# A Mamba2 layer with gated FFN: the product for the running state in two parts and three passes, behind the projection

## What was changed

`xds` and `bT` get a high and a low part in float32r. ACT copies `xds` to `xds_hi`; POOL subtracts it from `xds` into `xds_lo`; DVE copies the transposed B to the high part and subtracts for the low part. `xds_hi` lies in the room of `y` and `xds_lo` in that of `xds`. The product is three float32r passes for each half of 512 columns. On PE it moves from behind stretch 2 to behind the output projection of the chunk before (with q = 1: behind stretch 3 and ahead of the sum of squares). On DVE the update of `prev` moves behind `add_out` (with q = 1: behind the scaling of the output weights), and the write of `y` waits for the product.

```diff
--- before.py
+++ after.py
@@ -74,9 +74,9 @@
         E = sb("E", [P, 2, HG, P])
         ecsb = sb("ecsb", [P, XT, P])
         xdt = sb("xdt", [P, HG, HD])
-        xds = sb("xds", [P, HG, HD])
+        xds_lo, xds = sb_shared(("xds_lo", [P, HG, HD], F32R), ("xds", [P, HG, HD], F32))
         xD = sb("xD", [P, XT, P])
-        y = sb("y", [P, XT, P])
+        xds_hi, y = sb_shared(("xds_hi", [P, HG, HD], F32R), ("y", [P, XT, P], F32))
         prev = sb("prev", [P, HG, HD])
         cacc = sb("cacc", [P, 2, S])
         gst = sb("gst", [P, 2, S_CS, CPB, HG])
@@ -85,7 +85,7 @@
         chp = sb("chp", [P, 2, 2, XT])
         ident = sb("ident", [P, P])
         triu = sb("triu", [P, P])
-        bT = sb("bT", [P, P])
+        bT_room, bT = sb_shared(("bT_room", [P, 2, P], F32), ("bT", [P, 2, P], F32R))
         red = sb("red", [P, P])
         small = sb("small", [P, 8])
         bst = sb("bst", [P, 1, 6])
@@ -115,6 +115,7 @@
         csT = E[:, 0, 0:HALF, :]
         ecsT = E[:, 0, HALF:HG, :]
         dt = E[:, 1, 0:HALF, :].rearrange("p j l -> p (j l)")
+        last = bT_room[:, 0, :]
         bias_row, neg_row = xD[:, 0, :], xD[:, 1, :]
 
 
@@ -164,9 +165,12 @@
         xt_mm = sem("xt_mm")
         xdt_done = sem("xdt_done")
         xds_done = sem("xds_done")
+        xh_done = sem("xh_done")
+        xl_done = sem("xl_done")
         xd_done = sem("xd_done")
         cb_mm = sem("cb_mm")
         cb_out = sem("cb_out")
+        bt_hi = sem("bt_hi")
         bt_out = sem("bt_out")
         cs_done = sem("cs_done")
         yoff_mm = sem("yoff_mm")
@@ -392,7 +396,7 @@
             for i in range(1, NW):
                 load_piece(i)
             sp.dma_start(triu[:, :], tri).then_inc(const_in, 16)
-            sp.dma_start(bT[:, :], last_row).then_inc(const_in, 16)
+            sp.dma_start(last, last_row).then_inc(const_in, 16)
             sp.dma_start(ident[:, :], identity).then_inc(const_in, 16)
             load_cpar(0)
             load_chan(0)
@@ -531,6 +535,11 @@
                 pool.tensor_tensor(xds[:, :, :], xdt[:, :, :], heads(gst[:, u % 2, S_DEC, q, :]), ALU.mult
                                    ).then_inc(xds_done, 1)
 
+            def decayed_x_rest(n):
+                pool.wait_ge(xh_done, kS(n) + 1)
+                pool.tensor_tensor(xds_lo[:, :, :], xds[:, :, :], xds_hi[:, :, :].bitcast(F32), ALU.subtract
+                                   ).then_inc(xl_done, 1)
+
             def decayed_state(n):
                 u, q = divmod(n, CPB)
                 pool.wait_ge(yoff_mm, kO(n) + 1)
@@ -578,7 +587,11 @@
                     decayed_state(n)
                 if n:
                     y_rest(n - 1)
-                for job in j[1] + j[2]:
+                for job in j[1]:
+                    split_after(job)
+                if q < CPB - 1:
+                    decayed_x_rest(n)
+                for job in j[2]:
                     split_after(job)
                 if n:
                     rs(n - 1)
@@ -687,6 +700,14 @@
 
             def y_square(n):
                 act.activation(tview(pB), y[:, :, :], ACT.Square, scale=GC ** -0.5).then_inc(sq_done, 1)
+
+            def decayed_x_rounded(n):
+
+                act.wait_ge(xds_done, kS(n) + 1)
+                if n:
+                    act.wait_ge(y_lo, n)
+                    act.wait_ge(sq_done, n)
+                act.activation(xds_hi[:, :, :], xds[:, :, :], ACT.Copy).then_inc(xh_done, 1)
 
             def rectified(n, h):
                 ev = E[:, n % 2, h * HALF:(h + 1) * HALF, :]
@@ -746,6 +767,8 @@
                     scale_wo(u, XT // 2, XT)
                 flush()
                 evacuate(j[1])
+                if q < CPB - 1:
+                    decayed_x_rounded(n)
                 evacuate(j[2])
                 if n + 1 < NS:
                     rectified(n + 1, 0)
@@ -842,6 +865,7 @@
                 if n:
                     dve.wait_ge(sq_done, n)
                     dve.wait_ge(y_lo, n)
+                dve.wait_ge(st_mm, kS(n + 1))
                 dve.tensor_tensor(y[:, :, :], tview(pB), sg[:, u % 2, :, q * P:(q + 1) * P], ALU.mult
                                   ).then_inc(y_done, 1)
 
@@ -851,7 +875,10 @@
                 dve.tensor_tensor(cbm, cb_ps, triu[:, :], ALU.mult).then_inc(cb_out, 1)
                 dve.wait_ge(st_mm, kS(n))
                 if q < CPB - 1:
-                    dve.tensor_copy(bT[:, :], bt_ps).then_inc(bt_out, 1)
+                    dve.tensor_copy(bT[:, 0, :], bt_ps).then_inc(bt_hi, 1)
+                    dve.wait_ge(bt_hi, kS(n) + 1)
+                    dve.tensor_tensor(bT[:, 1, :], bt_ps, bT[:, 0, :].bitcast(F32), ALU.subtract
+                                      ).then_inc(bt_out, 1)
 
             def group_sums(u):
 
@@ -1002,17 +1029,18 @@
                         group_sums(u + 1)
                     exponents(n + 1, 0)
                 evacuate(j[2])
-                if q < CPB - 1:
-                    state(n)
                 if n + 1 < NS:
                     exponents(n + 1, 1)
                 if q == 1:
                     scale_wo(u, 0, XT)
+                    state(n)
                 if n:
                     mean_square(n - 1)
                 scores(n)
                 if n:
                     add_out(n - 1)
+                if q < CPB - 1 and q != 1:
+                    state(n)
                 if CPB * (G - 1) < n <= CPB * G:
                     dve.wait_ge(acc_done, n)
                     layernorms(n - 1 - CPB * (G - 1))
@@ -1166,6 +1194,21 @@
                         mm = pe.transpose(pA[:, r * 512 + t * HD:r * 512 + (t + 1) * HD],
                                           xc[rows_of, u % 2, t, q * P:(q + 1) * P], ident[rows_of, rows_of])
                 mm.then_inc(xt_mm, 1)
+
+            def chunk_state(n):
+                pe.wait_ge(xh_done, kS(n) + 1)
+                pe.wait_ge(bt_out, kS(n) + 1)
+                pe.wait_ge(xl_done, kS(n) + 1)
+                if n % CPB:
+                    pe.wait_ge(yo_done, kO(n) + 1)
+                else:
+                    pe.wait_ge(xdt_done, n + 1)
+                for h in range(2):
+                    for x, v in ((xds_hi, 0), (xds_hi, 1), (xds_lo, 0)):
+                        mm = pe.matmul(pA[:, h * 512:(h + 1) * 512], bT[:, v, :],
+                                       x[:, h * HALF:(h + 1) * HALF, :].rearrange("p a b -> p (a b)"),
+                                       start=(x is xds_hi and v == 0), stop=(x is xds_lo))
+                mm.then_inc(st_mm, 1)
 
             for h in range(2):
                 pe.wait_ge(hid_in[h], 16)
@@ -1185,7 +1228,7 @@
             run(before[XT:XT + 1])
             pe.wait_ge(pre_dve, 10)
             for c in range(2):
-                mm = pe.matmul(pB[:, c * 512:(c + 1) * 512], bT[:, :], csf[:, c * 512:(c + 1) * 512],
+                mm = pe.matmul(pB[:, c * 512:(c + 1) * 512], last, csf[:, c * 512:(c + 1) * 512],
                                start=True, stop=True)
             mm.then_inc(pre_pe, 1)
             for c in range(NCH):
@@ -1219,23 +1262,15 @@
                     mm.then_inc(yoff_mm, 1)
                 run(j[1])
                 run(j[2])
-                if q < CPB - 1:
-                    pe.wait_ge(xds_done, kS(n) + 1)
-                    pe.wait_ge(bt_out, kS(n) + 1)
-                    if q:
-                        pe.wait_ge(yo_done, kO(n) + 1)
-                    else:
-                        pe.wait_ge(xdt_done, n + 1)
-                    for h in range(2):
-                        mm = pe.matmul(pA[:, h * 512:(h + 1) * 512], bT[:, :],
-                                       xds[:, h * HALF:(h + 1) * HALF, :].rearrange("p a b -> p (a b)"),
-                                       start=True, stop=True)
-                    mm.then_inc(st_mm, 1)
                 if late(n):
                     run(j[3])
+                if q == 1:
+                    chunk_state(n)
                 if n:
                     square_sum(n - 1)
                     project_out(n - 1)
+                if q < CPB - 1 and q != 1:
+                    chunk_state(n)
                 if not late(n):
                     run(j[3])
                 run(j[4])
```

## The computation

```python
# hidden [2, 512, 512]; 128 heads of 64, 8 groups of 16 heads, state size 128, chunks of 128 tokens
proj = hidden @ in_proj_w.T                      # gate, xBC, dt
xBC = silu(causal_conv4(xBC) + conv_b)
x, Bm, Cm = split(xBC)
xdt = x * dt
scores = einsum('bclhn,bcshn->bchls', C, B) * Lmat
Ydiag = einsum('bchls,bcshp->bclhp', scores, xdt)
decay_states = exp(cs[..., -1:] - cs)
states = einsum('bclhn,bchl,bclhp->bchpn', B, decay_states, xdt)     # the product of the change
new = carry * exp(cs[..., -1]) + states                              # from chunk to chunk
Yoff = einsum('bclhn,bchpn,bchl->bclhp', C, prev, exp(cs))
yg = (Ydiag + Yoff + x * D) * silu(gate)
out = rmsnorm_per_group(yg) * norm_w @ out_proj_w.T
h = layernorm(hidden + out)
result = layernorm(h + (silu(h @ W_gate.T) * (h @ W_up.T)) @ W_down.T)
```

## Where the time went without the edit

| | before |
|---|---|
| median of 3 runs | 1807.91 us (1806.82 to 1809.47) |
| the profiled execution's own time | 1807.14 us |
| its span in the trace | 1805.3 us |
| PE busy | 1747.2 us (97%) |
| weight loads (PEld) | 1390.8 us (77%) |
| DVE busy | 1344.3 us (74%) |
| ACT busy | 1122.1 us (62%) |
| POOL busy | 888.5 us (49%) |
| mean granted TensorE clock | 0.992 of full speed |

### Profiler output for the unedited kernel

The page is one execution under the profiler, slowest core; times in us unless marked ns, Lnnn a source line. Parts: engine busy times, 40 slices in busy tenths (PEclk is TensorE's granted clock), DMA queues, the critical chain, the costliest instruction groups (busy, mean ns, idle before and its releaser), DMA issues. The chain is left out here.

```text
span 1805.3 us, 26833 instructions
## 1 busy us (share of the span) xinstructions
PE 1747.2 (97%) x10160; PEld 1390.8 (77%) x10160; DVE 1344.3 (74%) x1624; ACT 1122.1 (62%) x1466; POOL 888.5 (49%) x643
## 2 busy tenths in 40 slices
PE   7889999999999999899999999999999999999998
PEld 6668888887878787778888887878787877786583
DVE  4688888888888988788888888888888888563212
ACT  4776757676766666676757676776667676551120
POOL 3345555554555656355555454555655454453140
PEclk9999999999999999999999999999999999999999
DMA  4733535344534435344635353434435353533130
GB/s 140 245 110 104 173 105 173 106 159 115 156 100 148 128 115 169 106 144 128 208 106 173 100 162 105 157 110 133 146 115 162 110 159 100 162 84 99 30 91 24
DMA packets 166528, 233.00 MB, mean 129 GB/s; under 512 B 26272, under 2 KB 98592, under 8 KB 166144
## 3 DMA queue, kind: packets, MB, share of 16 engines
q1 hardware_dynamic: 166400, 231.28, 42.0%
HBM read 224.94 MB, written 6.29 MB: 128 GB/s over the span
## 5 line engine op out<-in xcount | busy, mean ns | idle before, releaser
L1096 PE MATMUL ring<-hid,w 128*128 128x512 f32 (+1 forms) x3984 | 966.7, 397 | 12.2 <-DVE hid L1024 4.9
L1096 PEld LDWEIGHTS ring<-hid,w 128*128 128x128 f32 (+1 forms) x3984 | 740.6, 189 | 185.7 <-issue 26.8
L509 POOL TENSOR_TENSOR w<-w_room,w 128x512 fp32r<-128x512 f32 (+1 forms) x332 | 424.6, 1287 | 476.0 <-ACT w L616 474.9
L784 DVE SCALAR_TENSOR_TENSOR cacc<-ring,cpar,cacc 128x511 f32<-128x511 f32 (+2 forms) x480 | 358.8, 748 | 223.3 <-ACT cacc L626 210.8
L626 ACT ACTIVATE cacc<-ring,cpar 128x512 f32<-128x512 f32 x160 | 123.8, 774 | 215.9 <-PE ring L1096 209.2
L616 ACT ACTIVATE w<-w_room 128x512 fp32r<-128x512 f32 (+1 forms) x332 | 203.9, 620 | 13.1 <-DMA w_room<-w_pieces 6.4
L694 ACT ACTIVATE E<-E 128x1024 f32<-128x1024 f32 x128 | 135.3, 1057 | 99.8 <-DVE E L867 99.2
L634 ACT ACTIVATE xc<-cacc 128x512 f32<-128x512 f32 x160 | 101.0, 631 | 117.9 <-DVE cacc L784 117.7
L867 DVE TENSOR_TENSOR E<-E,pM 128x1024 f32<-128x1024 f32 x128 | 155.1, 1212 | 1.7
L545 POOL TENSOR_TENSOR yhl<-y,yhl 128x1024 fp32r<-128x1024 f32 x64 | 153.4, 2397 | 0.0
L875 DVE TENSOR_TENSOR E<-E,pM 128x1024 f32<-128x1024 f32 x128 | 149.8, 1211 | 0.0
(11 more groups left out here) (103 smaller groups left out, 2062.5 us busy)
## 6 DMA issues: line engine op xcount, KB each, us to landing
w_room<-w_pieces SPq DMA_DIRECT2D x288, 256.0 KB, 3.0
E<-cs_rows SPq DMA_DIRECT2D x128, 512.0 KB, 4.7
wo_room<-w_out SPq DMA_DIRECT2D x64, 512.0 KB, 5.6
ecsb<-ecs_rows SPq DMA_DIRECT2D x96, 256.0 KB, 4.4
w_room<-ffn_gate SPq DMA_DIRECT2D x20, 256.0 KB, 3.2
w_room<-ffn_up SPq DMA_DIRECT2D x20, 256.0 KB, 3.2
wo_room<-hid_t SPq DMA_DIRECT2D x2, 1024.0 KB, 6.1
acc<-hid_rows SPq DMA_DIRECT2D x8, 256.0 KB, 3.8
```

What stands on the lines that cost most here:

```text
L509: pool.tensor_tensor(w[:, k, 1, :, 0:r], w_room[:, k, 1, :, 0:r], w[:, k, 0, :, 0:r].bitcast(F32), ALU.subtract).then_inc(w_lo, 1)
L784: dve.scalar_tensor_tensor(out=o, in0=bank(job)[:, 0:S - d], scalar=cpar[:, u % 2, t, TAPS - 1 - d:TAPS - d], in1=o, op0=ALU.mult, op1=ALU ...
L1096: mm = pe.matmul(bank(job)[0:r, :], w[:, wslot(job), x, k, 0:r], hid[:, v, k, :], start=(i == 0), stop=(i == len(passes) - 1))
```

## Expected

The prediction took the main loop to be bound by the TensorE stream, PE 97% busy. Second chunks add 10 us, the 32 other products give back 13 us: about -3 us, so 1805 us, range 1792 to 1817.

## Timing with the edit

Slower: a run takes 1.7% more time than it did.

The changed kernel takes 1838.8 us (1837.6 to 1840.0, 5 runs) against 1808.0 us (1806.8 to 1809.5, 5 runs) on the same chip: a ratio of 1.017 with a 95% interval of 1.0156 to 1.0184. It is 31 us slower. The profiled execution has a span of 1835.8 us, 30.5 us more than before.

What follows compares the result with a forecast made beforehand.

Steps and rivals of the forecast that it cites:

- The second chunk gets 0.6 us longer: Second chunk: PE waits 2.0 us for POOL's low part, is 1.6 us late; +0.6 us remains, 16 times: +10 us.
- The 1.0 us of slack: Second chunk: the 1.0 us PE would have waited for DVE's scores absorbs part of the 1.6 us lateness.
- The wait for the low part as the only cost: Only PE's second-chunk wait for POOL's subtraction was counted as a loss: +0.6 us, 16 times, +10 us.
- 0.4 us saved in each first and third chunk, 13 us in all: The 32 state products outside the second chunks, six float32r matmuls each, give back 0.4 us each: 13 us.
- No cost of the new place: First and third chunk: product behind 24 projection matmuls (5.4 us) hides the added work; no cost counted for the place.
- The way to the slower side: Third chunk's product waits about 0.5 us for POOL, second's half a microsecond more: adds 16 us, 1821 us; slower: chance 0.29.

## Afterwards

### Why the prediction was wrong

The forecast was 1805 us; it is 1838.8. **The main cause of the loss is that POOL's new subtraction, and the weight split that it pushes back, hold up two of DVE's eight output-weight splits in the second chunk of every group but the last.** They take 2.06 and 1.77 us instead of 0.74, the eight 7.72 instead of 5.38 us. DVE works without a gap there, its scores come later, and the second chunk grows from 24.32 to 26.49 us, 30.3 us over 14 regular groups. With the splits' second operand read from PSUM (which leaves out the low part of the output weights), every split took 0.74 us again and the kernel 1818.6 us, 20 us less, though PE waited about as long for the low part (31.8 against 33.3 us). And in the kernel before, one more POOL subtraction of the same size at about that place held up one split of each group by 1.15 us and made it 1834.0 us; 17 us of that lie in the second chunks, and 11 in third chunks, of which seven began with a granted clock of 0.50. Of the 11 us that remain without the hold-up, 10 lie in the second chunks, where PE's wait for the low part is then the limit: with that wait away as well, the kernel took 1802.6 us.

The Trainium skill, page "SBUF — State Buffer", section "Who interferes with whom", says that a DVE instruction with two SBUF inputs contends with a GpSimd instruction that reads SBUF, and that whichever is issued second is blocked until the first is done. The trace agrees: the held split began at 811.34 and ended at 813.40 us, 0.54 us after POOL's subtraction, and with one input in PSUM there was no hold-up beside the same POOL work.

Step by step:

- *The second chunk gets 0.6 us longer, because PE waits 2.0 us for the low part and 1.0 us of slack before the scores absorbs part.* The wait was 1.76 us in 15 groups, and with the splits undisturbed the second chunk was indeed 0.6 us longer than before (24.92 against 24.32 us). As the limit that PE alone would set, this term was right; as a forecast of the second chunk it was not, since that grew by 2.2 us.
- *The 1.0 us of slack, which the prediction let the wait for the low part use up.* This is the step that failed. It took the end of DVE's scores as fixed, though the wait for them was the sign that DVE sets the length of this chunk; and the wait did not vanish but grew to 1.5 us a group. The added work on DVE was put at nothing. DVE's list grew by 2.3 us through the splits and 0.3 us for the low part of B, and lost the 0.5 us in which it had waited for the product: +2.1 us, against the 2.2 us measured. POOL's added 2.4 us were followed to PE, which waits for the result, but not to what runs beside them on DVE. The times to see it were at hand: in the trace before, POOL was to be busy until 801.9 us and then with a weight split, and DVE's splits began at 801.67 us.
- *The wait for the low part as the only cost.* Its total in the trace after, 33.3 us, invites the same reading. With that wait alone taken away (PE's third pass read the high part again) the second chunk stayed at 26.53 us. The kernel got slower (1864.1 us): PE's idle time now lay at the end of the chunk, and the granted clock fell to 0.50 for 3.4 us at the start of nearly every third chunk, 1.6 us each.
- *0.4 us saved in each first and third chunk, 13 us in all.* The first chunk fell by 0.28 us (24.15 to 23.87), the third by 0.16; 5.5 us in the regular groups. The gain was over-estimated. That the low part is hidden there was right, but for the very first chunk of all: PE waited 6.9 us in it, and the start of the loop is 1.7 us longer.
- *No cost of the new place.* The new order alone, with the old float32 product, took 1816.0 us, 8 us more than before. Nearly 7 us of that are in the last group, where the product no longer fills PE's wait for the sum of squares; there the changed kernel loses 4.0 us too.
- *The way to the slower side* was sought in POOL being late for PE in the third chunk. There PE never waited for the low part.

With the hold-up and PE's wait both away, the kernel takes 1802.6 us, 0.3% faster than before. It has the cheaper product and the new place, so this is what the two together are worth here when nothing waits for the low part and no split is held up.

### What to carry to other kernels

Work put on an idle engine can slow another engine's instructions that merely run beside it: before POOL gets a new instruction, list what DVE runs with two SBUF inputs at that time and behind it, and look at which of these lies in a gapless stretch. A wait that the profile shows is worth only what the next limit leaves: before a new wait is called the cause, ask where the time would go if it went. And a group of instructions that no one touched and whose mean has changed (745 to 1014 ns) is the first row to look at.

### What the runs showed of the hardware

- POOL and DVE slow each other. The held-up splits ended 0.54 us after the POOL instruction, where 0.74 us is their whole duration. POOL's weight split that started while the first of them was still running took 1.74 us instead of 1.30. Before, with no overlap, the longest split was 749 ns.
- Where PE's idle time lies can matter as much as how long it is. With PE's wait of 1.8 us for the low part in the middle of the second chunk the clock stayed up; with that wait gone and the chunk just as long, PE was busy for 2.2 us in a stretch of 4.5 us near its end, and the granted clock then was 0.50 for 3.4 us. The kernel with one wait less was 25 us slower. In the kernel before with POOL's low part of y made twice, seven groups lost the clock at the same place, and the others, with the same second chunk of 25.5 us, did not. In the last 4.5 us of the second chunk PE was busy for 3.0 us in these groups, and just as long in those that kept the clock and in the changed kernel, where it stayed up. What decides between them these runs don't tell.
